# Graph attention on one core: source-bin tiles of 128 edges instead of 512, rings of eight groups, eight sums per pair

### What is the reference?

```python
def _L1_gnn_ref(h, edge_index, w, fc_w, fc_b, bias):
    ...
    hp = jnp.einsum('nf,hfo->hno', h, w)
    ...
    e = a_src[:, src] + a_dst[:, dst] + fc_b[0]
    e = jax.nn.leaky_relu(e, negative_slope=0.2)
    seg_max = jax.ops.segment_max(e.T, src, num_segments=n)
    e = jnp.exp(e - seg_max.T[:, src])
    seg_sum = jax.ops.segment_sum(e.T, src, num_segments=n)
    att = e / seg_sum.T[:, src]
    msg = att[:, :, None] * hp[:, dst, :]
    agg = jax.vmap(lambda m: jax.ops.segment_sum(m, src, num_segments=n))(msg)
    out = agg.mean(axis=0) + bias
```

### Which lines change?

A group of four tiles now has four table entries, one per tile of 128 edges, each with its own start and bin. With pieces of 128 edges the table's bound falls from 220 to 202 turns of four groups, so there are 808 groups in 404 pairs. SyncE loads a group's ends with four transfers (8 bytes per partition each) instead of one of 32 bytes, and reads 16 table entries for every four groups. The rings of ends and far rows are eight groups deep. TensorE and VectorE read eight bins per pair instead of two. Each tile gets its own PSUM sum, two to a bank in four banks, each bank used by every pair. VectorE adds the eight sums one by one, each waiting for the one before it; four of them stand after the wait for the gathers two pairs ahead. The kernel's other path, for scores whose bound is too wide, is changed in the same way. Scratch memory of the sort is shared, and the table's two rows are loaded at other points.

```diff
-PIECES = {"by_dst": 4, "by_src": 1}
+PIECES = {"by_dst": 4, "by_src": 4}
...
-SRC_DEEP = 16
+SRC_DEEP = 8
+SRC_PIECES = PIECES["by_src"]
+SRC_PIECE = GROUP // SRC_PIECES
+SRC_COLUMNS = PER // SRC_PIECES
...
         def load_ends(sp):
...
-                at = values(nc, mybir.EngineType.SP, entry[0], i * SRC_DEEP, SRC_DEEP, EDGES)
                 for s in range(SRC_DEEP):
+                    if s % SLOTS == 0:
+                        at = values(nc, mybir.EngineType.SP, entry[0], (i * SRC_DEEP + s) * SRC_PIECES,
+                                    SLOTS * SRC_PIECES, EDGES)
                     sp.wait_ge(far_free[s], i + 1)
-                    sp.dma_start(ends[s], k.ends_by_src[bass.ds(at[s], GROUP), :].rearrange("(p j) w -> p j w", p=P)
-                                 ).then_inc(ends_in[s], 16)
+                    for h in range(SRC_PIECES):
+                        sp.dma_start(ends[s][:, h * SRC_COLUMNS:(h + 1) * SRC_COLUMNS, :],
+                                     k.ends_by_src[bass.ds(at[s % SLOTS * SRC_PIECES + h], SRC_PIECE), :].rearrange(
+                                         "(p j) w -> p j w", p=P)).then_inc(ends_in[s], 16)
...
+            def accumulate(i, q, n, at):
+                h, piece = n // (SRC_PIECES // 2), n % (SRC_PIECES // 2)
+                if piece == 0:
+                    dve.wait_ge(p_part_ready[h], i * PAIRS + q + 1)
+                sums = k.attention[:, bass.ds(at[n] * (HEADS * W), HEADS * W)]
+                return step(dve.tensor_tensor(sums, sums, part[h][:, piece * HEADS * W:(piece + 1) * HEADS * W], ALU.add))
+
+            def accumulate_next(i, q, n, at, before):
+
+                if before is not None:
+                    wait(before)
+                    free_part(n)
+                return accumulate(i, q, n, at)
+
+            def free_part(n):
+
+                if n % (SRC_PIECES // 2) == 0:
+                    dve.sem_inc(p_part_free[n // (SRC_PIECES // 2) - 1], 1)
+
+            ADDED = 2 * SRC_PIECES
...
             def one_pair(i, q, first, last, n_local):
...
                 if not (first and q < 2):
-                    at = bins(i * SRC_DEEP + 2 * q - 4, 2)
+                    at = bins((i * SRC_DEEP + 2 * q - 4) * SRC_PIECES, ADDED)
                 if not (first and q < 1):
                     messages(i, q - 1)
                 n_raw = raw_scores(i, q)
+                n_added = None
                 if at is not None:
-                    n_first = accumulate(i, q - 2, 0, at[0])
+                    for n in range(ADDED // 4):
+                        n_added = accumulate_next(i, q - 2, n, at, n_added)
                 wait(n_raw)
                 n_leaky = leaky_scores(q)
                 if at is not None:
-                    wait(n_first)
-                    n_added = accumulate(i, q - 2, 1, at[1])
+                    for n in range(ADDED // 4, ADDED // 2):
+                        n_added = accumulate_next(i, q - 2, n, at, n_added)
                 if not (first and q < 1):
                     free_far(i, q - 1)
                 wait(n_leaky)
                 n_less = less_bounds(q)
                 if not (last and q >= PAIRS - 2):
                     n_local = local_nodes(i, q + 2)
                 if at is not None:
-                    wait(n_added)
-                    dve.sem_inc(p_part_free[q % 2], 1)
+                    n_added = accumulate_next(i, q - 2, ADDED // 2, at, n_added)
                 wait(n_less)
                 cap_scores(q)
+                if at is not None:
+                    for n in range(ADDED // 2 + 1, ADDED):
+                        n_added = accumulate_next(i, q - 2, n, at, n_added)
+                    wait(n_added)
+                    free_part(ADDED)
                 return n_local
...
             def sum_nodes(i, q):
                 pe.wait_ge(p_message_ready[q % 2], nth(i, q))
                 pe.wait_ge(p_hot_widened[q % 2], nth(i, q))
-                pe.wait_ge(p_part_free[q % 2], nth(i, q))
-                for g in range(2):
-                    for j in range(PER):
-                        last = pe.matmul(part[q % 2][:, g * HEADS * W:(g + 1) * HEADS * W], hot_pair(q)[:, g, j, :],
-                                         message_pair(q)[:, g * PER + j, :], start=(j == 0), stop=(j == PER - 1))
-                last.then_inc(p_part_ready[q % 2], 1)
+                for h in range(4):
+                    pe.wait_ge(p_part_free[h], i * PAIRS + q + 1)
+                    for j in range(2 * h % PER, 2 * h % PER + 2):
+                        at = j % 2 // SRC_COLUMNS * HEADS * W
+                        last = pe.matmul(part[h][:, at:at + HEADS * W], hot_pair(q)[:, h // 2, j, :],
+                                         message_pair(q)[:, h // 2 * PER + j, :], start=(j % SRC_COLUMNS == 0),
+                                         stop=(j % SRC_COLUMNS == SRC_COLUMNS - 1))
+                    last.then_inc(p_part_ready[h], 1)
```

More of the change, by code:

```diff
@@ L649, in _ @@
         def _(sp):
+            sp.dma_start(k.entry["by_src"][1], k.entry_dram["by_src"][1:2, 0:LISTED["by_src"]]).then_inc(far_stored, 16)
             sp.wait_ge(far_ready, 1)
@@ L653, in _ @@
             sp.dma_start(last, k.far_rows[0:LAST, BINS - 1, :]).then_inc(far_stored, 16)
-            sp.wait_ge(far_stored, 32)
+            sp.wait_ge(far_stored, 48)
         @block.vector
@@ L1217, in _ @@
             store_table(act, k, q, "by_src", table_made, table_stored)
-            load_table(act, k, "by_src", table_loaded)
+            act.dma_start(k.entry["by_src"][0], k.entry_dram["by_src"][0:1, 0:LISTED["by_src"]]).then_inc(table_loaded, 16)
+            act.dma_start(k.first_node["by_src"][:],
+                          k.node_dram["by_src"][0:LISTED["by_src"]].partition_broadcast(P)).then_inc(table_loaded, 16)
+            act.wait_ge(table_loaded, 32)
             with loop(act, 0, SWAPS) as n:
@@ L2097, in attend @@
         scaled = ctx.enter_context(nc.sbuf_tensor("att_scaled", [P, HEADS, W], F32))
-        masked_ps = ctx.enter_context(nc.psum_tensor("att_masked_ps", [P, HEADS, PER * P], F32))
+        masked_ps = ctx.enter_context(nc.psum_tensor("att_masked_ps", [P, 2, PER * P], F32))
         hot_ps = ctx.enter_context(nc.psum_tensor("att_hot_ps", [P, PER * P], F32))
         terms_ps = ctx.enter_context(nc.psum_tensor("att_terms_ps", [P, PER, P], F32))
-        part = [ctx.enter_context(nc.psum_tensor(f"att_part{s}", [P, 512], F32)) for s in range(2)]
+        part = [ctx.enter_context(nc.psum_tensor(f"att_part{s}", [P, 512], F32)) for s in range(4)]
+        turned_heads = masked_ps[:].rearrange("p b n -> p (b n)")[:, 0:HEADS * SRC_COLUMNS * P].rearrange(
+            "p (h n) -> p h n", h=HEADS)
         ends_all = sb("ends", [P, SRC_DEEP, PER, 2], I32, 1)[0]
@@ L2119, in nth @@
             return i * (PAIRS // 2) + q // 2 + 1
-        hot, absent = sb("hot", [P, PER, P], F32, 2), sb("absent", [P, PER, P], F32, 2)
-        hot_turned = sb("hot_turned", [P, PER * P], F32, 2)
+        hot, absent = sb("hot", [P, SRC_COLUMNS, P], F32, 2), sb("absent", [P, SRC_COLUMNS, P], F32, 2)
+        hot_turned = sb("hot_turned", [P, SRC_COLUMNS * P], F32, 2)
         turned_all = sb("turned_all", [P, SLOTS, PER * P], BF16, 1)[0]
-        local = sb("local", [P, PER], F32, 2)
+        local = sb("local", [P, SRC_COLUMNS], F32, 2)
         p_local = sb("p_local", [P, 2 * PER], BF16, 2)
@@ L2129, in attend @@
         p_score = sb("p_score", [P, 2, 2 * PER, HEADS], F32, 2)
-        share = sb("share", [P, PER, HEADS], F32, 2)
-        score = [b[:, :, 0:PER] for b in p_score]
+        share = sb("share", [P, SRC_COLUMNS, HEADS], F32, 2)
+        score = [b[:, :, 0:SRC_COLUMNS] for b in p_score]
         message_all = sb("message_all", [P, SLOTS, PER, HEADS * W], F32, 1)[0]
-        message = [message_all[:, s] for s in range(2)]
+        message = [message_all[:, s, 0:SRC_COLUMNS] for s in range(2)]
         node_parts = sb("node_parts", [P, BINS, PARTS, 2 * HEADS], BF16, 1)[0]
@@ L2142, in short_ps @@
         def short_ps(b):
-            return masked_ps[:, b, 0:PER * P // 2].bitcast(BF16)
+            return masked_ps[:, b % 2, 0:PER * P // 2].bitcast(BF16)
         def turned_short(b):
@@ L2163, in attend, with unit, unit_turn @@
         entry, first_node = k.entry["by_src"], k.first_node["by_src"]
+        def unit(u):
+            return far[u // SRC_PIECES][:, u % SRC_PIECES * SRC_COLUMNS:(u % SRC_PIECES + 1) * SRC_COLUMNS]
+        def unit_turn(i, u):
+            return i * (SRC_DEEP * SRC_PIECES // 2) + u // 2 + 1
         def load_ends(sp):
@@ L2178, in gather_rows @@
                 for s in range(SRC_DEEP):
-                    pool.wait_ge(ends_in[s], (i + 1) * 16)
+                    pool.wait_ge(ends_in[s], (i + 1) * (16 * SRC_PIECES))
                     pool.sem_inc(begun, 1)
@@ L2192, in general_vector, with select @@
                 dve.sem_inc(part_free[c], 1)
-            def select(i, s):
```

(142 more changed lines are left out.)

32 lines of the change are left out of this document (17 added, 15 removed).

### What does the profiler show before the change?

How to read it: one execution, slowest core, us unless ns; L and a number is a source line. 1 busy time by engine, 2 the same in 40 slices (tenths; PEclk the granted TensorE clock), 3 DMA queues, 4 the chain that set the end, 5 groups by cost and what they waited for, 6 DMA issues and landing times. The chain is left out here.

```text
span 18571.4 us, 329440 instructions
## 1 busy us (share of the span) xinstructions
PE 12163.3 (65%) x75855; PEld 10273.7 (55%) x75857; DVE 12724.6 (69%) x29436; ACT 8594.0 (46%) x17507; POOL 10861.3 (58%) x10898
## 2 busy tenths in 40 slices
PE   1344444444455555555458888888888888888887
PEld 0343443444444444444435555555578888888887
DVE  8835445432333333333269998999899999999999
ACT  5622222222333333333248887888655555555554
POOL 4777777776677777777410000000078888888887
PEclk8555555555666666666579999999989999999998
DMA  2122332213111111111723332333222222222223
GB/s 68 15 32 38 44 44 34 37 24 15 19 17 17 17 17 17 17 17 17 11 75 105 105 106 89 105 106 105 84 50 45 45 45 45 45 45 45 45 45 41
DMA packets 2093199, 878.93 MB, mean 47 GB/s; under 512 B 1776185, under 2 KB 1887386, under 8 KB 2089372
## 3 DMA queue, kind: packets, MB, share of 16 engines
q1 hardware_dynamic: 1304906, 568.58, 11.9%
q0 software_dynamic: 321792, 237.88, 10.7%
q10 hardware_dynamic: 466260, 70.16, 2.5%
HBM read 815.65 MB, written 59.70 MB: 47 GB/s over the span
## 5 line engine op out<-in xcount | busy, mean ns | idle before, releaser
L2847 POOL DMA_INDIRECT conv_far<-conv_rows x3232 | 3066.1, 949 | 2859.9 <-DMA tile_ends<-ends_by_src,window_of_tile 2009.2
L2182 POOL DMA_INDIRECT att_far_all<-far_rows_of_nodes,att_ends x3520 | 3331.3, 946 | 1271.0 <-issue 1068.5
L843 POOL DMA_INDIRECT weighted_far<-in_x_dram,weighted_rows x3232 | 3303.8, 1022 | 996.9 <-issue 985.0
L1105 PE MATMUL weighted_total<-weighted_message,weighted_hot 128*128 128x33 f32 x6464 | 1544.5, 404 | 2562.3 <-ACT weighted_message L1157 2457.3
L1666 PE MATMUL hop_sums_ps<-hop_hots,place_i 128*96 128x512 bf16 x11904 | 2828.6, 381 | 385.4 <-issue 380.3
L2968 PE MATMUL conv_radial_a<-radial,conv_hidden 128*128 128x256 f32 x6464 | 2665.8, 498 | 375.4 <-DVE conv_products_b L3106 301.4
L1105 PEld LDWEIGHTS weighted_total<-weighted_message,weighted_hot 128*128 128x128 f32 x6464 | 1440.0, 328 | 2626.9 <-issue 2626.8
L1592 DVE TENSOR_SCALAR hop_hots<-hop_wide_iota,hop_nodes 128x512 bf16<-128x512 f16 x10416 | 2841.6, 335 | 2.6 <-PE hop_sums_ps L1666 2.6
L2428 DVE TENSOR_TENSOR att_p_local<-att_ends,first_node_by_src 128x8 bf16<-128x8 int32 x440 | 76.0, 173 | 3126.5 <-DMA att_far_all<-far_rows_of_nodes,att_ends 3126.5
L1666 PEld LDWEIGHTS hop_sums_ps<-hop_hots,place_i 128*96 128x96 bf16 x11904 | 1346.3, 123 | 1382.0 <-issue 473.2
L2968 PEld LDWEIGHTS conv_radial_a<-radial,conv_hidden 128*128 128x128 f32 x6464 | 1804.4, 327 | 437.1 <-issue 426.9
(11 more groups left out here) (349 smaller groups left out, 21720.6 us busy)
## 6 DMA issues: line engine op xcount, KB each, us to landing
hop_line<-sources_of_tiles SPq DMA_DIRECT2D x744, 512.0 KB
conv_weights<-weight_by_group SPq DMA_DIRECT2D x808, 128.0 KB
att_far_all<-far_rows_of_nodes,att_ends POOLq DMA_INDIRECT x3520, 2.4
weighted_far<-in_x_dram,weighted_rows POOLq DMA_INDIRECT x3232, 2.4
conv_rows<-edges_by_dst SPq DMA_DIRECT2D x3232, 4.0 KB
conv_far<-conv_rows POOLq DMA_INDIRECT x3232
codes<-codes ACTq DMA_DIRECT2D x14, 2048.0 KB, 6.9
codes<-codes ACTq DMA_DIRECT2D x56, 512.0 KB, 5.6
```

The lines of the kernel that those rows point to most:

```text
L843: pool.indirect_dma_start(far[s][:, j, :], None, table, bass.IndirectOffsetOnAxis(ap=rows[s][:, j, 0:1].bitcast(I32), axis=0)).then_inc(ga ...
L1105: last = pe.matmul(total[:].rearrange("p n c -> p (n c)")[:, bass.ds(at[s % SLOTS * HALVES + j // COLUMNS], width)], hot[b][:, j, :], mess ...
L2182: pool.indirect_dma_start(far[s][:, j, :], None, k.far_dram, bass.IndirectOffsetOnAxis(ap=ends[s][:, j, 1:2], axis=0)).then_inc(gathered[s ...
L2847: pool.indirect_dma_start(far[s][:, j, :], None, k.conv_dram, bass.IndirectOffsetOnAxis(ap=rows[s][:, j, 0:1].bitcast(I32), axis=0)).then_ ...
```

### How long did it take before?

| | before |
|---|---|
| timed, median of 3 | 18588.48 us (18585.06 to 18592.0) |
| the profiled execution's own time | 18573.11 us |
| its span | 18571.4 us |
| attention, first to last gather | 4719.7 to 9185.8 us |
| VectorE busy over the whole span | 12724.6 us (69%) |
| GpSimd busy over the whole span | 10861.3 us (58%) |

### What happened to the run time?

New time over old: 1.0197, so slower.

The changed kernel takes 18954.03 us (median of 4 runs, 18950.33 to 18959.23), the kernel before 18588.22 us beside it. The ratio is 1.0197, with a 95% interval from 1.0185 to 1.021: 366 us slower.

A forecast was written before the change was run, and what follows sets the result against it. The prediction took GpSimd's gathers to bound the attention stage: 18588 less 360 for 36 pairs, less 50 at the stage's end, plus 81 for the ring's loop, gives 18259 us. It predicted 18250 us, between 18140 and 18400.

The forecast's parts named there:

- the gathers bound the stage and 36 pairs fewer are worth 360 us: Attention stage: GpSimd's gathers set 10.0 us per pair of groups; removing 288 gathers, 36 pairs, saves 360 us.
- the end of the stage would be 50 us shorter: Attention stage's end: late gathers put down to empty groups filling the table; pieces of 128 need fewer, saving 50 us.
- half the ring makes a loop of landing, release, loads and gathers: Ring of eight groups: loop takes 20.4 us for two pairs against 20.0 for gathers; 10.2 us a pair costs 81 us.
- the release: Ring slots come free 5.2 us after a pair's rows land, instead of 2.8, because of VectorE's added adds.
- The banks: TensorE's sums: the last two banks wait for late adds and may put the release off further; no size given.
- 11.4 were put: GpSimd, in the ring's loop: eight gathers and the last one's landing take 8.75 + 2.64 = 11.4 us.
- the prediction's sum: Whole kernel: 18588 - 360 - 50 + 81 = 18259 us, with 10.2 us a pair.
- the four loads of a group and their landing take 3.8 us: SyncE, in the ring's loop: four loads per group, 0.42 us each, and their landing take about 3.8 us.
- six more adds fit into VectorE's wait: VectorE: six more adds of 0.28 us per pair fit in its 7.01 us wait for gathers.
- The way to the other side: Late loads and sums held back by one bank set: over 11.0 us a pair, about 18620 us; slower given 0.03.
- the whole forecast gain of 338: Whole kernel: the predicted fall from 18588 us to 18250 us; faster given 0.94.

### Why was the prediction wrong?

**The cause, outright.** The changed kernel is 366 us slower because a loop through the ring of eight groups takes 23.8 to 24 us for two pairs of groups, where 16 gathers alone take 20.0. Its parts are the landing of a pair's rows, the release of the slots of an earlier pair, the loads of edge ends into those slots, and the gathers that fill them. GpSimd then waits for edge ends 948.7 us in all. Two cures show it, each with the rest of the change left in: rings of 16 groups alone give 18320.68 us instead of 18954.03, and moving the last four of a pair's adds, and with them the release of three of the four banks, ahead of the wait for the gathers, with the ring at eight, gives 18219.18 us. The short ring in the kernel before costs nothing that shows (18589.24 against 18581.82 us, ratio 1.0003 with an interval that holds 1).

**That the gathers bound the stage and 36 pairs fewer are worth 360 us: right.** With the last four adds of a pair moved ahead of the wait the attention, from the first gather to the last message, takes 8864.8 - 4728.7 = 4136 us, before the change 9224.5 - 4719.7 = 4505. That is 369 us less, though a pair takes 10.11 us there instead of 10.0.

**That the end of the stage would be 50 us shorter: right in size.** Beyond its pairs at their steady pace the stage of the kernel before has 4505 - 4400 = 105 us, that with the four adds moved 4136 - 404 x 10.11 = 52. That this comes from fewer empty groups was only argued; no run varied their number alone.

**That half the ring makes a loop of landing, release, loads and gathers: right, and it was the one that bound.** The loop was put at 20.4 us; it measured 23.8. The step that failed is the release, put at 5.2 us after the landing, which was 7.9. Some 2.0 of these 2.7 us were missed on TensorE, in two ways. The other 0.7 is VectorE's own work, four adds before the one-hot and four behind the raw scores, which was in the sum but put too short: with TensorE's spreading made short the release still comes 5.9 us after the landing.

- The banks were said to hold back the last two of four sums and perhaps put the release off "further", with nothing for it in the sum. It was the last three of four: the release of the second bank stands in the code with the fifth add, behind the wait for the gathers. So TensorE sums for 3.2 us after the landing before it can spread the node terms. In the kernel before, the sums and the spreading for the next pair were done before the next landing.
- The spreading (TensorE's 24 small matmuls that bring the node terms to the edges) was left at its old length. Each of the 24 now has a register operation for its address before it, and they take 2.98 us. Before there were six of these operations for the 24, done while TensorE still summed, and the matmuls took 0.75 us. With the change left in but only six of these operations the same 24 matmuls took 0.95 us and the kernel 18565.11 us: 389 us for this term alone, enough to bring it back to the time of before.

Together they bring the raw scores 6.1 us after the landing. With six register operations it is 4.1: VectorE's own work before them, four adds, the one-hot and the messages, takes that long. With the last four adds moved ahead of the wait it is 2.2, and the release comes at 3.9.

The rest of the loop's miss is small. From the first of a pair's gathers to the pair's landing it was 11.9 us where 11.4 were put; one of the eight gathers took 1.28 us instead of 0.94. With the measured 11.96 us a pair in place of 10.2 the prediction's sum gives 18259 + 404 x 1.76 = 18970 us, 16 from the measured time: the other terms held.

**That the four loads of a group and their landing take 3.8 us: near, at 4.1.** SyncE starts one every 0.52 us. With a single load per group it was 2.45 us, and the kernel took 18594.31 us, 360 us less. This cost was in the sum, but its weight was not seen: in a loop that binds, the 1.6 us between the two are worth 0.8 us a pair (0.89 measured, 11.96 - 11.07).

**That six more adds fit into VectorE's wait: true of the time, misleading for the place.** VectorE still waits 1521.2 us for gathers. The adds hurt by standing between the landing and the release, and by holding the banks; with the last four moved ahead of the wait all eight are still made, and a pair takes 10.11 us.

**The way to the other side** was named as late loads and sums held back by the single set of banks, over 11.0 us a pair and 18620 us. That is what came, at 12.0 us a pair, with the long spreading as a part that it did not name, but it was given 3 chances in 100. An estimated loop of 20.4 us against a bound of 20.0 left no slack for such confidence: every microsecond missed in it is worth 404 x 0.5 = 202 us, so a miss of 1.7 us takes the whole forecast gain of 338.

### What carries over to other kernels?

Before a ring is made shorter or work is put behind a wait, walk the loop once around: landing, consumer, release, reload, landing, through every engine that must act between the wait and the release, and divide it by the groups that the ring lets run ahead. If it comes within a few per cent of the bound, an engine's idle time says little: 2.0 us of TensorE, which was busy 68% of the stage (2595 of 3800 us), cost 389 us here. Put work that needs no new data ahead of the wait, and the release of buffers with it, and count the register operations as well as the matmuls when a loop of small matmuls gets one address each.

### What did the runs show of the hardware?

A register operation between small matmuls costs more than its own time. Its rows last 46 ns each. In the kernel before, none of the six operations of a pair fell between the spreading's matmuls; they ran ahead, and the matmuls started 26 ns apart in the median. With one operation before each matmul they started 124 ns apart (24 in 2.98 us). In the changed kernel with six operations for 24 matmuls the median was again 27 ns.

A gather that starts on GpSimd while the one-hot runs on VectorE, a comparison with both inputs in SBUF, takes longer than the usual 0.94 us. In the changed kernel with rings of 16 groups, 322 gathers between 4800 and 8600 us started so and took 1.23 us on average, up to 1.42; the others took 0.94. That is 91 us more over 372 pairs, near all of what a pair takes above 10.0 us there (10.23). One that had already started was not longer: in the kernel before, a gather from 7002.58 took 0.94 us with the one-hot at 7002.99, and the one-hot, at 0.68 us, was not longer either. So the phase in which the two engines run moves the pace of a stage that GpSimd bounds. This rests on when the rows start; no run varied the one-hot alone. The Trainium skill, page "SBUF — State Buffer", section "Who interferes with whom", says that a VectorE instruction with two SBUF inputs contends with a GpSimd instruction that reads SBUF, and that the issue order decides who blocks. The trace agrees where the one-hot issued first, with the numbers above; where the gather issued first, it shows neither engine held up.
